# Two tiles of the output projection moved between the two halves of the probs-by-v block, in a two-layer transformer kernel

### What does this kernel compute?

```python
def _L0_xattn_ref(query, kv, Wq, bq, Wkv, bkv, Wo, bo):
    q = (query @ Wq + bq).reshape(B, L, NKV, G, HDIM)
    k_, v_ = jnp.split(kv @ Wkv + bkv, 2, axis=-1)
    ...
    scores = jnp.einsum('blkgd,bmkd->bkglm', q, k) * scale
    attn = jax.nn.softmax(scores, axis=-1)
    o = jnp.einsum('bkglm,bmkd->blkgd', attn, v).reshape(B, L, NHEAD * HDIM)
    return o @ Wo + bo

x = x + _L0_xattn_ref(_layernorm(x, axis=-1), ctx_4096, ...)
x = x + _L0_ffn_ref(_layernorm(x, axis=-1), ...)
x = x + _L1_xattn_ref(_layernorm(x, axis=-1), ctx_4096, ctx_4096, pos_BxS2, mask_BxSxS2_ik0, ...)
x = x + _L1_ffn_ref(_layernorm(x, axis=-1), ...)
```

### What does the change do?

In the steps that are neither first nor last, output tiles 2 and 3 are no longer projected before PV, but between PV d = 0 and PV d = 1. VectorE adds tiles 2 and 3 to x after the lo parts of the first two o pairs instead of before them. The last step is only written in another way; its order stays. Instructions, operands and semaphores stay the same.

```diff
@@ TensorE, step
                     pe.wait_ge(a["qk_read"], s * 5 + 5 + GH)
                     project_out(a, lambda j: bank(h, j), (0, 1))
+                if last:
+                    project_out(a, lambda j: bank(h, j), (2,))
                 if not last:
                     pe.wait_ge(a["qk_read"], s * 5 + 10)
-                if not first:
-                    project_out(a, lambda j: bank(h, j), (2,) if last else (2, 3))
                 if tables_too:
                     look_up_tables(0)
@@ TensorE, step, inside the loop over d
                                 if stop and b % 2:
                                     mm.then_inc(a["pv_ready"], 1)
-                    if d == 0 and last:
-                        project_out(a, lambda j: bank(h, j), (3,))
+                    if d == 0 and not first:
+                        project_out(a, lambda j: bank(h, j), (3,) if last else (2, 3))
                     if d == 0 and tables_too:
                         look_up_tables(1)
                         pe.wait_ge(tables_out, 2)
@@ VectorE, step
                 if last:
                     add_out(a, s, 0, (2,), norm=4 * layer_of(a) + 2)
                 elif not first:
-                    add_out(a, s, 1 - h)
+                    add_out(a, s, 1 - h, (0, 1))
                 o_low((0, 1))
                 if last:
                     add_out(a, s, 0, (3,), norm=4 * layer_of(a) + 2)
                     norm_finish(4 * layer_of(a) + 2)
+                if not first and not last:
+                    add_out(a, s, 1 - h, (2, 3))
                 o_low((2, 3))
```

### Where does the old version spend its time?

How to read it: one execution, slowest core, us unless ns; L and a number is a source line. 1 busy time by engine, 2 the same in 40 slices (tenths; PEclk the granted TensorE clock), 3 DMA queues, 4 the chain that set the end, 5 groups by cost and what they waited for, 6 DMA issues and landing times.

```text
span 1299.6 us, 17567 instructions
## 1 busy us (share of the span) xinstructions
PE 1187.6 (91%) x6264; PEld 951.5 (73%) x6264; DVE 757.3 (58%) x1819; ACT 428.3 (33%) x756; POOL 405.6 (31%) x249
## 2 busy tenths in 40 slices
PE   5799999999999999999999999999999999996404
PEld 4678888888888888777778888888888888875201
DVE  7523333333333333375876666666666677678998
ACT  3352434343434343332332323122323232246204
POOL 6231313131313131250462525353535353220002
PEclk9899999999999999999989999999999999998757
DMA  7220202020201011010210110102020201000001
GB/s 235 81 74 9 74 8 73 8 73 8 71 10 55 25 34 39 10 57 1 81 67 16 34 47 14 67 2 79 0 81 0 81 0 35 1 2 1 0 0 65
DMA packets 45267, 52.55 MB, mean 40 GB/s; under 512 B 7216, under 2 KB 24752, under 8 KB 45232
## 3 DMA queue, kind: packets, MB, share of 16 engines
q1 hardware_dynamic: 44656, 51.81, 12.0%
q10 hardware_dynamic: 576, 0.28, 0.1%
HBM read 49.98 MB, written 2.10 MB: 40 GB/s over the span
## 4 chain that ended last, share of the span: by engine, by line
PE 82%; DVE 13%; ACT 2%; issue 1%; DMA 1%; POOL 1%; DVEq 0%; SPq 0%; ACTq 0%
PE ring L384 23%; PE ring L386 22%; PE ring L385 22%; PE scores L467 4%; PE ring L544 4%; DVE rot L1374 2%; DVE rot L1370 2%; PE scores L511 2%; PE scores L477 2%; DVE rot L1372 2%; PE ring L516 1%; DMA wq_raw<-in_wq 1%; PE scores L400 1%; POOL wo_lo L931 1%; DVE z_lo L1090 1%
## 5 line engine op out<-in xcount | busy, mean ns | idle before, releaser
L384 PE MATMUL ring<-wo_hi,o_hi 128*128 128x512 f32 x512 | 203.4, 397 | 3.6 <-POOL wo_lo L931 3.5
L384 PE MATMUL ring<-z_hi,wq_hi 128*128 128x512 f32 x512 | 203.1, 397 | 1.9 <-DVE z_lo L1090 1.9
L386 PE MATMUL ring<-z_hi,wq_lo 128*128 128x512 f32 x512 | 200.3, 391 | 0.0
L385 PE MATMUL ring<-z_lo,wq_hi 128*128 128x512 f32 x512 | 200.0, 391 | 0.0
L386 PE MATMUL ring<-wo_hi,o_lo 128*128 128x512 f32 x512 | 199.8, 390 | 0.0
L385 PE MATMUL ring<-wo_lo,o_hi 128*128 128x512 f32 x512 | 199.4, 389 | 0.0
L1111 DVE TENSOR_TENSOR x<-ring,x 128x512 f32<-128x512 f32 x128 | 88.4, 691 | 189.5 <-PE ring L386 189.4
L969 POOL TENSOR_TENSOR probs<-probs,row_inv_sb 128x512 f32<-128x512 f32 x64 | 65.6, 1046 | 337.9 <-DVE row_inv_sb L1141 337.9
L773 ACT ACTIVATE o_hi<-ring 128x512 fp32r<-128x512 f32 x128 | 68.3, 602 | 270.7 <-PE ring L544 270.7
L1150 DVE TENSOR_TENSOR probs_t_lo<-scores,probs_t_hi 128x512 fp32r<-128x512 f32 x64 | 41.2, 686 | 172.6 <-ACT probs_t_hi L752 171.9
L1156 DVE TENSOR_TENSOR o_lo<-ring,o_hi 128x512 fp32r<-128x512 f32 x128 | 81.2, 685 | 56.4 <-ACT o_hi L773 56.2
(11 more groups left out here) (248 smaller groups left out, 2149.8 us busy)
## 6 DMA issues: line engine op xcount, KB each, us to landing
wq_raw<-in_wq SPq DMA_DIRECT2D x16, 1024.0 KB, 7.1
wo_raw<-in_wo SPq DMA_DIRECT2D x16, 1024.0 KB, 5.3
x<-in_x SPq DMA_DIRECT2D x2, 1024.0 KB, 9.8
wk_raw<-in_wkv SPq DMA_DIRECT2D x8, 256.0 KB, 6.4
wv_raw<-in_wkv SPq DMA_DIRECT2D x8, 256.0 KB, 2.7
wk_raw<-in_wk SPq DMA_DIRECT2D x8, 256.0 KB, 7.3
wv_raw<-in_wv SPq DMA_DIRECT2D x8, 256.0 KB, 2.6
out_x<-x SPq DMA_DIRECT2D x8, 256.0 KB, 2.2
```

Of the source, the lines that this page charges most:

```text
L384: pe.matmul(dst, hi_a[c], hi_b[c], start=(c == 0), stop=False)
L385: pe.matmul(dst, hi_a[c], lo_b[c], start=False, stop=False)
L386: last = pe.matmul(dst, lo_a[c], hi_b[c], start=False, stop=stop and c == n - 1)
```

### How long did it take before?

| | |
|---|---|
| median of 3 runs | 1301.57 us (1301.16 to 1301.98) |
| the profiled execution | 1301.16 us, span 1299.6 us |
| busy share of the span | TensorE 91%, VectorE 58%, ScalarE 33%, GpSimd 31% |
| TensorE busy, layer 0's steps, 84 to 560 us | 474.26 of 476.00 us, granted clock 1.00 |
| TensorE busy, layer 1's steps, 740 to 1145 us | 403.26 of 405.00 us, granted clock 1.00 |
| TensorE's listed waits in these stretches | 1.7 us, one, for wo_lo, in each; 0.4 us for z_lo at the end of the first |
| granted clock, 1148.20 to 1155.98 us (a last step) | 1.00 |
| first output-projection matmul of the step in layer 1 shown below | starts at 888.50 us |

### What was expected?

The prediction took TensorE to bound both attention loops, with hardly any idle time. Cutting PV in 28 middle steps at 0.46 us each adds 12.9 us to the kernel before, for 1314.3 us, range 1309 to 1317; slower 0.92.

### What happened to the run time?

Change in run time: +0.79%.

The changed kernel took 1312.12 us (median of 4 runs, 1311.51 to 1312.64) against 1301.78 us for the kernel before (4 runs, 1301.16 to 1302.62): ratio 1.0079, 95% interval 1.0061 to 1.0096, slower by 10.3 us. The profiled execution took 1312.32 us, with a span of 1310.8 us; its mean granted clock was 0.967, and that of before 0.964.

The account below looks back on a forecast made before the run.

Parts of the forecast that it names:

- TensorE bounds the loops and has no idle time for the change to fill: Both attention loops: TensorE busy 474.26 of 476.00 us and 403.26 of 405.00; the rest almost wholly one 1.7 us wait each.
- the cost could be read from the last step of each layer: Last step, PV already cut: halves together 1.84 us against 1.62 unbroken (0.22 more), output tile 2.99 against 2.72 (0.27 more).
- each half of PV pays as in that last step: Middle steps: PV halves cost as in the last step, 0.90 and 0.94 us, 0.22 more than the unbroken block.
- The sum, 28 x 0.46 = 12.9 us: 14 middle steps in each layer, about 0.45 to 0.49 us more a step, taken as 0.46: 12.9 us.
- there would be no new wait: First half of PV needs v_lo after two output tiles, not four; layer 1: v_lo done at 891.61, tiles end at 893.9.
- earlier evictions would profit only the waits for wo_lo: ScalarE evicts two of four pairs earlier; only the 1.7 us waits before the last step could profit, by 0.2 each.
- The strongest way to no slowdown: Part of 0.46 us belongs to last-step neighbours, earlier evictions remove small hidden waits: 1300 to 1303 us; same 0.05, faster 0.03.
- two more changes between kinds of matmul: TensorE, each middle step: PV cut in two by 24 projection matmuls adds two changes of kind, about 0.45 to 0.49 us.

### Why was the prediction right?

The main cause: TensorE, which is idle for only 1.7 us in 476 us of the first layer's steps and in 405 us of the second's, pays 0.43 us for every cut of the probs-by-v block (PV, pairs of 64-row matmuls) by matmuls of the output projection (128 rows). The change makes 28 such cuts: 12.1 us, of which 11.2 us remain between the two profiles and 10.3 us between the medians (1301.78 to 1312.12 us). With one cut more in each of those steps the kernel took 1324.47 us, 0.89 us a step above the kernel before. With PV's matmuls on all 128 rows, the kernel with the cut took 1337.21 us and that without it 1337.42: the same cut, the same order and waits, and 0.02 us a step instead of 0.43.

Step by step:

- That TensorE bounds the loops and has no idle time for the change to fill: right. It is idle for 1.74 us of 476 and of 405 us before, and for 1.51 us of 486 and 1.52 us of 415 after. The one wait behind these numbers, for wo_lo, lies in the last step of the layer and not, as was said, just before it, so the changed steps have still less: in both kernels the profile lists 0.2 us in the 14 of layer 0 and nothing in the 13 last of layer 1.
- That the cost could be read from the last step of each layer, where PV was already cut: right in kind and nearly in size. There the halves take 0.90 and 0.94 us against 1.62 whole, and the output tile between them 2.99 against 2.72, 0.22 and 0.27 more. In the changed middle steps the halves take 0.90 and 0.90, and two tiles 5.71, again 0.27 above two unbroken ones. A step grew from 33.23 to 33.67 us.
- That each half of PV pays as in that last step: 0.04 us too much. The last step's second half isn't a pure price of the border. The program lets the projection behind it start only after VectorE's addition of tile 3, which in the kernel before reads

```profile
1155.14 0.69 DVE L1111 TENSOR_TENSOR x<-ring,x 128x512 f32<-128x512 f32 x1 [1.07 <-PE ring L386]
```

  It ends at 1155.83 and the projection starts at 1155.98, 0.15 us later; in the changed kernel it ends at 1167.01 and the projection starts at 1167.16, 0.15 again. The profile lists no wait there, so this is read from the order and the times, and no run tested it. The first half, which a projection follows too but no such wait, took 0.90.
- The sum, 28 x 0.46 = 12.9 us: 0.8 us too much, since 28 x 0.434 = 12.1. The two differences add up to 0.49 and not to 0.46; the prediction gives no reason for the smaller value, and that it came nearer is luck. The starting time and the sum make 1301.57 + 12.9 = 1314.5, where 1314.3 was forecast. Another 0.9 us is time outside the changed steps, for which the sum had no term: 0.70 us more ahead of step 1 of layer 0, 1.13 us less between the layers, where 24.49 us at a granted clock of 0.93 became 23.65 at 0.98, and 0.53 us less than the cuts alone would give in step 1 of layer 1 and the rest together. Clock and time were seen together there; why the clock fell for a shorter time wasn't tested. The last 0.9 us is that the two profiled executions lie further apart (1301.16 and 1312.32) than the medians.
- That there would be no new wait: right. v_lo, which the first half of PV now needs two output tiles sooner, ends 2.6 us before PV begins in layer 1. No new wait of TensorE in the loops is listed.
- That earlier evictions would profit only the waits for wo_lo, by 0.2 us each: the two waits fell from 3.5 to 3.0 us together, 0.25 each. Whether the evictions did that wasn't tested, as TensorE also reaches them later.
- The strongest way to no slowdown, that part of the cost belonged to the neighbours in the last step and that hidden small waits would vanish: only the 0.04 us above is of that sort. With VectorE back in its old order and TensorE in the new one the kernel took 1312.54 us, so VectorE's part of the change neither cost nor gave anything.

The forecast named two more changes between kinds of matmul as the cost. What the runs add is which property counts at this border: the number of rows, 64 beside 128. PV on rows 0 to 63 only, where the two matmuls of a pair take 0.24 us together and show no overlap, still paid 0.42 us a step for the cut; from 1344.85 to 1358.09 us it is 13.2 us, more than 28 x 0.42 = 11.8, as 1.56 us came in a stretch without a cut, at a granted clock of 0.91 after 0.98. The Trainium skill, TensorEngine Tiling (Array Packing), section Key Properties, says that a change of tiling mode, and not merely of tile, drains TensorE. By that rule, the runs agree: PV cut with 64-row matmuls paid 0.42 to 0.43 us for two such changes, and PV cut with 128-row matmuls 0.02. That what takes the time is a drain, no run shows by itself.

### What carries over to other kernels?

When TensorE has no idle time in a loop, count the borders between 64-row and 128-row matmuls in its order: here each cut of a block, two borders, cost 0.43 us, and 28 of them 12 us, with no wait of TensorE on another engine to show for it. Keep matmuls on the same number of rows together. Whether such a cut pays where it fills a longer wait wasn't tested; no loop step here had such a wait. To cost a new order blind, look for a place in the trace that already has it, read starts of matmuls, not durations, and check that no wait for another engine hides in its gaps.

### What wasn't expected of the hardware

- The price falls on both sides of a border, and in more than a gap. TensorE in the changed kernel, the first half of PV in a middle step of layer 0 (start, duration):

```profile
338.11 0.39 PE L386 MATMUL ring<-wo_hi,o_lo 128*128 128x512 f32 x1
338.43 0.38 PE L544 MATMUL ring<-probs_t_hi,v_hi 64*128 64x256 f32 x2
338.65 0.28 PE L544 MATMUL ring<-probs_t_lo,v_hi 64*128 64x256 f32 x2
338.77 0.28 PE L544 MATMUL ring<-probs_t_hi,v_lo 64*128 64x256 f32 x2
...
339.12 0.28 PE L544 MATMUL ring<-probs_t_hi,v_lo 64*128 64x256 f32 x2
339.33 0.50 PE L384 MATMUL ring<-wo_hi,o_hi 128*128 128x512 f32 x1
339.67 0.40 PE L385 MATMUL ring<-wo_lo,o_hi 128*128 128x512 f32 x1
339.91 0.40 PE L386 MATMUL ring<-wo_hi,o_lo 128*128 128x512 f32 x1
```

Into PV, 338.11 to 338.43 is 0.32 us where 0.23 is the rhythm of the projection, and the second pair follows the first after 0.22 where 0.12 is the rhythm of PV. Out of it, 0.21 stands for 0.12 and then 0.34 for 0.23. That is 0.19 and 0.20 us, and some of the next matmuls come 0.01 us apart later than usual until the rhythm is back, which makes up the rest of the 0.43.
- Behind a border the weight load no longer runs ahead of its matmul. The weight loads of the same stretch:

```profile
337.89 0.19 PEld L386 LDWEIGHTS ring<-wo_hi,o_lo 128*128 128x128 f32 x1
338.43 0.19 PEld L544 LDWEIGHTS ring<-probs_t_hi,v_hi 64*128 64x128 f32 x2 [0.35 <-issue]
...
339.33 0.19 PEld L384 LDWEIGHTS ring<-wo_hi,o_hi 128*128 128x128 f32 x1
339.44 0.19 PEld L385 LDWEIGHTS ring<-wo_lo,o_hi 128*128 128x128 f32 x1
```

The last load ahead of PV is listed 0.22 us before its matmul (337.89 and 338.11), the first one of PV and the first one of the projection behind it at the same time as theirs (338.43 and 339.33). With PV on 128 rows the load at the border came 0.22 us ahead of its matmul (344.10 and 344.32). Whether this is the cause of the price or goes along with it, the runs don't separate.
- It is not tied to two matmuls that run side by side: a cut still cost 0.42 us a step where both matmuls of a pair used the same rows, and 0.02 with 128 rows.
- It is not tied to 64 rows alone. The scores matmuls take 128 rows and a weight of 64 columns, and with PV on 128 rows they still began 0.33 us after its last matmuls instead of 0.24, and the projection behind them took 0.34 instead of 0.23 to its second matmul. Behind transposes on 128 rows and 128 columns the second matmul of a projection came late as well (888.82 after 888.50 in the kernel before, 0.32 us). What all these borders have in common wasn't tested.
- A pair of 64-row matmuls on the two halves of the rows takes 0.12 us, and a pair on the same half 0.24, as much as two on 128 rows.
